# Adding expert rows into token sums in DRAM by indirect transfers, instead of gathering them at the end

### Which function is being tuned?

```python
aff = sigmoid(h @ wa)                       # (B, S, 16)
topk_p, topk_i = top_k(aff, 2)
topk_p = topk_p / sum(topk_p, axis=-1, keepdims=True)
# expert: w2( gelu(g(h) + gb_) * (w1(h) + b1) ) + b2, hidden width 256
routed = sum over the token's two experts of topk_p * expert(h)
shared = sum over both shared experts of expert(h)
x = x + gb * (h + shared + routed)          # gb: |gb| >= 0.25, one row per sequence
```

### Which lines change?

Each row scattered to `xs_d` gets five more numbers (`EXT`): its destination row, its two experts and its two shares. In each block VectorE works out each row's share from them (`meta`), scales the result by it on the way out of PSUM, and Pool adds the 128 rows to `acc_d` in DRAM with an indirect transfer with addition (`place`), at the token's row (padding rows go to rows of their own). An addition is issued only when the one before has landed, as two blocks can hold rows of the same token. `acc_d` starts as the token's sum divided by the gate: the residual is multiplied by a reciprocal row, and shared outputs are added without the gate. At the end `acc_d` is loaded with plain loads, multiplied by the gate and stored. The queues are exchanged: Pool loads the block's rows, SyncE loads the weights. The diff, cut to its core:

```diff
--- before
+++ after
@@ Kernel, second norm @@
-        self.xs_d = d("xs_d", [NBLK * PB, D], F32)
-        self.y_d = d("y_d", [NBLK * PB, D], F32)
+        self.xs_d = d("xs_d", [NBLK * PB, RW], F32)
+        self.acc_d = d("acc_d", [B * S + NBLK * PB, D], F32)
...
-        tiles(t, t, row(3), ALU.mult, ch.sem)
+        tiles(x, x, row(3), ALU.mult, ch.sem)
@@ stage_ffn, SyncE @@
                 def keep(b):
                     sp.wait_ge(base_ok, b * TB + TB)
-                    sp.dma_start(K.sum_d[b].rearrange("t p n -> p t n"), bt[:, :, :]).then_inc(bt_out, 16)
+                    sp.dma_start(K.acc_d[b * S:(b + 1) * S].rearrange("(t p) n -> p t n", p=P), bt[:, :, :]).then_inc(bt_out, 16)
...
-                def store(k, v):
-                    sp.wait_ge(yo_ok, k + 1)
-                    sp.dma_start(K.y_d[bass.ds(k * PB, PB), :], yo[:, v]).then_inc(y_out[v], 16)
...
+                def expert(e, i, s):
+
+                    sp.wait_ge(oo, sp.value_load(lead[0:1, bass.ds(e - 2, 1)], min_val=1, max_val=NBLK))
+                    sp.sem_inc(step_p, 1)
+                    sp.dma_start(ring1[:, s].rearrange("p c s n -> p (c s n)").bitcast(F32),
+                                 K.w1s_d[bass.ds(e, 1)].rearrange("a p c s n -> (a p) (c s n)")).then_inc(rw_in[s], 16)
...
                 for v in range(2):
-                    sp.wait_ge(y_out[v], 16 * ((NBLK - v + 1) // 2) + 16)
...
+                    sp.wait_ge(y_out[v], 16 * ((NBLK - v + 1) // 2))
+                for b in range(B):
+                    sp.dma_start(got[:, b * TB:(b + 1) * TB] if b < LAST else N.x[:, :, :], K.acc_d[b * S:(b + 1) * S].rearrange("(t p) n -> p t n", p=P)
+                                 ).then_inc(a_in[b], 16)
@@ GpSimd @@
-                for i, t in enumerate(turns):
...
-                    for k in range(TOP):
-                        pool.indirect_dma_start(out=got[:, n * TOP + k], out_offset=None, in_=K.y_d,
...
+                def load_x(k, u):
+                    pool.dma_start(xg[:, u], K.xs_d[bass.ds(k * PB, PB), :]).then_inc(x_in[u], 16)
+
+                def place(v, u):
+                    pool.indirect_dma_start(out=K.acc_d, out_offset=bass.IndirectOffsetOnAxis(ap=dest[:, u:u + 1], axis=0),
+                                            in_=yo[:, v], in_offset=None, compute_op=ALU.add).then_inc(y_out[v], 16)
...
+                def step(j, u):
+                    k = j * XS + u
+                    if left(j, u, XS):
+                        pool.wait_ge(meta_ok, k + 1)
+                        pool.sem_inc(step_q, 1)
+                        load_x(k + XS, u)
+                    if past(j, u, 1):
+                        pool.wait_ge(yo_ok, k)
+                        if past(j, u, 2):
+                            pool.wait_ge(y_out[u % 2], 16 * (j * 2 + u // 2))
+                        pool.sem_inc(step_q, 1)
+                        place((u + 1) % 2, (u + 3) % XS)
@@ VectorE @@
-                    tt_(ys[:, t % 2], po[:, t % 2], gb, ALU.mult).then_inc(so_ok, 1)
-                    dve.wait_ge(so_ok, n + 1)
-                    tt_(dst, dst, ys[:, t % 2], ALU.add).then_inc(base_ok, 1)
+                    tt_(dst, po[:, t % 2], dst, ALU.add).then_inc(base_ok, 1)
...
+                def meta(k, u):
+
+                    info = lambda i, n: xg[:, u, D + i:D + i + n]
+                    tt_(own[:, u, 0:2], info(1, 2), mine[:, bass.ds(k, 1)].broadcast_to([P, 2]), ALU.is_equal).then_inc(mch, 1)
+                    v.tensor_copy(dest[:, u:u + 1], info(0, 1))
+                    dve.wait_ge(mch, k * 2 + 1)
+                    tt_(own[:, u, 2:4], own[:, u, 0:2], info(3, 2), ALU.mult).then_inc(mch, 1)
+                    dve.wait_ge(mch, k * 2 + 2)
+                    tt_(own[:, u, 2:3], own[:, u, 2:3], own[:, u, 3:4], ALU.add).then_inc(meta_ok, 1)
+
+                def rows(k, j, u, fresh):
                     dve.wait_ge(oo, k + 1)
-                    dve.wait_ge(y_out[u % 2], j)
-                    v.tensor_copy(yo[:, u % 2], po[:, u % 2]).then_inc(yo_ok, 1)
+                    dve.wait_ge(meta_ok, k + 1)
+                    if not fresh:
+                        dve.wait_ge(y_out[u % 2], j)
+                    v.tensor_scalar(yo[:, u % 2], po[:, u % 2], own[:, u % XS, 2:3], None, ALU.mult).then_inc(yo_ok, 1)
...
+                def scaled(ts):
+                    for t in ts:
...
+                        tt_(done(t), done(t) if t >= LAST * TB else got[:, t], gb4[:, t // TB], ALU.mult).then_inc(o_ok, 1)
```

More of the change, by code:

```diff
@@ L36 @@
 VECS = 6
+EXT = 5
+RW = D + EXT
 class Chain:
@@ L253, in stage_front @@
         cr = lambda b: cr_ if b < FEW else A.cv
-        wcst = N.h[:, :, :].rearrange("p a n -> p (a n)")[:, 0:DC * NC].rearrange("p (c n) -> p c n", c=DC)
+        wcst = N.h_w[:, :, :].rearrange("p a n -> p (a n)")[:, 0:DC * NC].rearrange("p (c n) -> p c n", c=DC)
         wst = qs[:, :, :, :].bitcast(F32).rearrange("p a b n -> p (a b n)").rearrange("p (c n) -> p c n", c=DC)
@@ L331, in store_mod @@
                 sp.wait_ge(mod_ok, v - 1)
-                sp.dma_start(K.mod_d[:, v * D:(v + 1) * D], W.mrow[:, v % 2]).then_inc(mod_out[v % 2], 16)
+                if v < 5:
+                    sp.dma_start(K.mod_d[:, v * D:(v + 1) * D], W.mrow[:, v % 2]).then_inc(mod_out[v % 2], 16)
+                else:
+                    sp.dma_start(K.mod_d[:, 0:D], W.mrow[:, v % 2]).then_inc(mod_out[v % 2], 16)
+                    sp.dma_start(K.mod_d[:, v * D:(v + 1) * D], W.msgn[:, :]).then_inc(mod_out[v % 2], 16)
             sp.dma_start(K.ident[:, :], K.ins["c_const"][0]).then_inc(const_in, 16)
@@ L377, in sync @@
                 sp.wait_ge(out_s[u], 32 * (H // 2))
-                sp.wait_ge(mod_out[u], 16 * (len(MODS) // 2))
+                sp.wait_ge(mod_out[u], 16 * (len(MODS) // 2 + u))
             for i in range(2):
@@ L560, in mod_row @@
                     ch.after(nc.vector.tensor_tensor(m, m, W.msgn[:, :], ALU.mult))
+                if v == 5:
+                    ch.after(nc.vector.reciprocal(W.msgn[:, :], m))
                 dve.sem_inc(mod_ok, 1)
@@ L784, in __init__ @@
         self.t = sb("n_t", [P, TB, D], F32)
-        self.h = sb("n_h", [P, TB, D], F32)
-        self.rows = sb("n_rows", [P, 4, D], F32)
+        self.h_w = sb("n_h", [P, TB, RW], F32)
+        self.rows_w = sb("n_rows", [P, 4, RW], F32)
+        self.h, self.rows = self.h_w[:, :, 0:D], self.rows_w[:, :, 0:D]
         self.b2 = sb("n_b2", [P, D], F32)
@@ L799, in sems @@
         self.h2_out, self.base_out, self.xs_zero = s("n_h2_out"), s("n_base_out"), s("n_xs_zero")
+        self.named = s("n_named")
     def prepare(self, pool):
@@ L803, in prepare @@
         self.chain = Chain(pool, self.pch)
-        self.chain.after(nc.gpsimd.memset(self.h[:, :, :], 0.0))
+        self.chain.after(nc.gpsimd.memset(self.h_w[:, :, :], 0.0))
+        for t in range(TB):
+            pool.dma_start(self.h_w[:, t, D:D + 1], self.K.ins["c_row"]).then_inc(self.named, 16)
+        self.chain.after(nc.gpsimd.memset(self.h_w[:, :, D + 1:D + 3], -1.0))
+        pool.wait_ge(self.named, 16 * TB)
+        for t in range(TB):
+            self.chain.after(nc.gpsimd.tensor_scalar(self.h_w[:, t, D:D + 1], self.h_w[:, t, D:D + 1], float(B * S + t * P),
+                                                     None, ALU.add))
         nc.gpsimd.memset(self.acc[:, :, :], 0.0).then_inc(self.acc_used, 1)
@@ L814, in load @@
         pool.dma_start(self.x[:, :, :], K.ins["L0_attn_x"][b].rearrange("(t p) n -> p t n", p=P)).then_inc(self.loaded, 16)
-        pool.dma_start(self.rows[:, :, :].rearrange("p v n -> p (v n)"),
-                       K.mod_d[b:b + 1, 2 * D:6 * D].broadcast_to([P, 4 * D])).then_inc(self.loaded, 16)
+        pool.dma_start(self.rows[:, :, :], K.mod_d[b:b + 1, 2 * D:6 * D].broadcast_to([P, 4 * D]).rearrange("p (v n) -> p v n", v=4)
+                       ).then_inc(self.loaded, 16)
     def steps(self, pool, b, n, base, freed=None, ready=None):
@@ L1079, in _ @@
                     pool.wait_ge(pv, 4 + r // TB)
-                    pool.dma_start(K.xs_d[r * P:(r + n) * P].rearrange("(t p) n -> p t n", p=P), N.h[:, 0:n]).then_inc(N.xs_zero, 16)
+                    if r:
+                        pool.wait_ge(N.xs_zero, 16 * (r // TB))
+                        N.chain.after(nc.gpsimd.tensor_scalar(N.h_w[:, :, D:D + 1], N.h_w[:, :, D:D + 1], float(TB * P), None, ALU.add))
+                    pool.dma_start(K.xs_d[r * P:(r + n) * P].rearrange("(t p) n -> p t n", p=P), N.h_w[:, 0:n]).then_inc(N.xs_zero, 16)
                 pool.wait_ge(N.xs_zero, 16 * (-(-NBLK // TB)))
@@ L1340, in stage_ffn @@
     XS = 4
-    NA = 8
     NS = E + E * E + NBLK + P
@@ L1359, in stage_ffn @@
         with ExitStack() as own:
-            hx = sb("s_hx", [P, 2, TB, D], F32, own)
+            hx = sb("s_hx", [P, 2, TB, RW], F32, own)
         with ExitStack() as own:
@@ L1364, in stage_ffn @@
             bs = sb("s_bs", [P, 2, 2 * F], F32R, own)
```

(200 more changed lines are left out.)

13 lines of the change are left out of this document (removed).

### What does the profiler show before the change?

How to read it: one execution, slowest core, us unless ns; L and a number is a source line. 1 busy time by engine, 2 the same in 40 slices (tenths; PEclk the granted TensorE clock), 3 DMA queues, 4 the chain that set the end, 5 groups by cost and what they waited for, 6 DMA issues and landing times. The chain is left out here.

```text
span 1448.0 us, 23314 instructions
## 1 busy us (share of the span) xinstructions
PE 1360.0 (94%) x7060; PEld 1143.6 (79%) x7060; DVE 831.2 (57%) x1710; ACT 671.7 (46%) x1551; POOL 384.8 (27%) x309
## 2 busy tenths in 40 slices
PE   6999987999999999999999999997999998999993
PEld 3666776888888888888888888886877787887872
DVE  5787754655666666656766566654463443443448
ACT  3243325666666566666667666652312222332322
POOL 0343462100003090030830305505644000000035
PEclk9999999999999999999999999997999999999997
DMA  9999867998887669776799766846458588888258
GB/s 291 377 382 350 302 249 249 352 320 304 299 317 256 221 224 313 237 280 228 276 360 352 244 200 223 292 175 246 153 197 325 189 333 299 326 305 316 94 160 276
DMA packets 172842, 394.21 MB, mean 272 GB/s; under 512 B 23848, under 2 KB 81260, under 8 KB 160736
## 3 DMA queue, kind: packets, MB, share of 16 engines
q1 hardware_dynamic: 155520, 297.04, 59.2%
q0 software_dynamic: 17248, 96.22, 17.8%
HBM read 245.84 MB, written 146.83 MB: 271 GB/s over the span
## 5 line engine op out<-in xcount | busy, mean ns | idle before, releaser
L1112 ACT ACTIVATE a_pr<-a_pr,a_stat 128x128 f32<-128x128 f32 (+3 forms) x256 | 141.9, 555 | 114.6 <-DVE a_stat L1185 114.3
L1282 PEld LDWEIGHTS a_psY<-a_pT,a_cv 128*128 128x128 f32 x768 | 124.2, 189 | 15.7 <-issue 2.1
L1282 PE MATMUL a_psY<-a_pT,a_cv 128*128 128x256 f32 (+2 forms) x768 | 134.7, 324 | 1.9 <-DVE a_pT L1204 1.9
L1185 DVE CUSTOM_DVE_ANT_0 a_pr<-a_psS,f_mask 128x128 f32<-128x128 f32 (+3 forms) x256 | 114.5, 485 | 29.5 <-PE a_psS L1270 28.9
L1118 ACT ACTIVATE a_pr<-a_pr,a_stat 128x128 f32<-128x128 f32 (+3 forms) x256 | 122.2, 549 | 0.0
L1128 ACT ACTIVATE a_oT<-a_psY 128x512 fp32r<-128x512 f32 x64 | 38.2, 597 | 153.1 <-PE a_psY L1282 153.1
L102 PE MATMUL a_psX<-a_hT,a_wqk 128*128 128x512 f32 (+1 forms) x256 | 101.0, 395 | 8.0 <-issue 4.2
L1215 DVE TENSOR_TENSOR n_acc<-a_psZ,n_acc 128x512 f32<-128x512 f32 x125 | 86.4, 691 | 35.5 <-PE a_psZ L104 34.0
L1199 DVE TENSOR_TENSOR a_oT<-a_psY,a_oT 128x512 fp32r<-128x512 f32 x64 | 44.2, 691 | 106.9 <-ACT a_oT L1128 106.9
L103 PE MATMUL a_psX<-a_hT,a_wqk 128*128 128x512 f32 (+1 forms) x256 | 101.3, 396 | 0.0
L104 PE MATMUL a_psX<-a_hT,a_wqk 128*128 128x512 f32 (+1 forms) x256 | 101.2, 395 | 0.0
(11 more groups left out here) (311 smaller groups left out, 3436.6 us busy)
## 6 DMA issues: line engine op xcount, KB each, us to landing
w1s_d<-a_ws SPq DMA_DIRECT2D x72, 512.0 KB, 3.6
a_wqk<-wqk_d SPq DMA_DIRECT2D x64, 512.0 KB, 4.8
a_mh<-mhl_d SPq DMA_DIRECT2D x32, 1024.0 KB, 6.1
s_ring<-w1s_d POOLq DMA_DIRECT2D x13, 2048.0 KB, 8.9
w2s_d<-a_ws SPq DMA_DIRECT2D x72, 256.0 KB, 4.2
qpe_d<-p_qs SPq DMA_DIRECT2D x16, 1024.0 KB, 5.1
a_rw<-in_L_ffn_rw SPq DMA_DIRECT2D x128, 128.0 KB, 3.7
a_qpe<-qpe_d SPq DMA_DIRECT2D x64, 256.0 KB, 3.3
```

Source lines behind the costliest of these rows:

```text
L1112: nc.scalar.activation(pr[i], pr[i], ACT.Exp, bias=nmax[:, i:i + 1], scale=-1.0, accum_out=rsum[:, i:i + 1]).then_inc(ex, 1)
L1185: nc.vector.tensor_tensor_reduce(out=pr[i], in0=score[i][:, 0:w], in1=mask[:, S - w:S], scale=-1.0, scalar=3e38, op0=ALU.add, op1=ALU.min, ...
L1282: m = nc.tensor.matmul(psY[:, q0:S], cv[:, j, cs], pT[:, ps, o:o + w], start=n == 0, stop=n == 11)
```

### How long did it take before?

| what | value |
|---|---|
| median of 3 runs | 1444.1 us (1444.09 to 1450.53) |
| the profiled execution | 1449.62 us, span 1448.0 us |
| PE busy | 1360.0 us (94%) |
| VectorE busy | 831.2 us (57%) |
| ScalarE busy | 671.7 us (46%) |
| Pool busy | 384.8 us (27%) |
| DMA traffic | 394.21 MB, mean 272 GB/s |
| last 48 us, in two halves of 24 us: PE busy | 20.85 us, 4.77 us |
| the same, DMA share | 0.89, 0.73 |

### Did it help?

The kernel now needs 5.2% more time.

The changed kernel takes 1522.46 us (median of 10 runs) against 1449.01 us (10 runs of the kernel before): a ratio of 1.052, 95% interval 1.0489 to 1.0551. It is slower by 5%, some 73 us.

What follows compares the result with a forecast made beforehand. The last 60 us were held bound by the combine after the expert blocks; with PE as the end, 14 us less (1434 in place of 1448), reduced by labels and a longer start to net 12: 1432 us, range 1426 to 1466.

Steps and rivals of the forecast that it cites:

- What the tail gains: Behind the block loop: gathers, scaling and two of three VectorE passes leave; end near 1434 in place of 1448, 14 us less.
- What the loop costs: In the block loop: one addition in flight must take under 5.2 us in all, or blocks stretch; called close.
- the danger: In each block: a plain store, 3.8 us to landing, becomes an indirect addition, about 1 us issuing, each waiting for the last.
- a little quicker: In the block loop: a lone addition against the spreading's crowded indirect scatters, which landed 5.3 us after issue.
- the condition: In the block loop: one addition in flight must take under 5.2 us in all, or the blocks stretch.
- The price for the other side: In the loop: additions 6.1 us start to start, 0.9 us over, 47 blocks add 42 us, about 1474 us; slower 0.33.
- the weights have slack: In the block loop: given beside the quicker lone addition as support for additions keeping within 5.2 us; no size given.
- two result tiles and two PSUM tiles: In the block loop: they soak up single late additions, not a higher mean.
- Ahead of the loop: Before the blocks: about 1 us of labels ahead of the spreading and a slightly longer start, turning 14 us into net 12.

### Why was the prediction wrong?

It forecast 1432 us, 12 us faster than the kernel before. The measured time is 1522.46 us, 73 us slower.

**Main cause.** Each indirect addition waits until the one before has landed, and its round trip is longer than a block. PE comes to a block about every 5.2 us. An addition with quiet DMA engines takes 5.68 us from start to start (mean of 33 distances). One that meets an expert's 3 MB of weights takes 11.2 us (mean of 13, one per expert loaded in the loop). Together 33 x 5.68 + 13 x 11.2 = 333 us for 46 distances, 7.24 us each, and that is the pace of the loop: 336.1 us in place of 258.5. Against 5.2 us a block, the quiet excess is 46 x 0.48 = 22 us and the bursts add 13 x 5.5 = 72 us (estimates from these distances). With the wait taken away (additions to four buffers in turn, up to two in flight) the kernel took 1449.7 us; with overwriting scatters in place of additions but the wait kept, 1457.3 us; with neither wait nor addition, 1432.0 us; with a third of the weight bytes in the loop and all else kept, 1469.0 us.

- **What the tail gains: right.** The prediction said that dropping the 32 gathers and two of three VectorE passes makes PE the end and takes 14 us off. The stretch behind the loop fell from 57.6 to 44.8 us, 12.8 less, and the last matmul ends the chain. The kernel with neither addition nor wait took 1432.0 us, the very time forecast, but partly by luck: behind its loop it gained 15.2 us, its loop was 5.9 us shorter, which the prediction did not have, and its start cost more than forecast (see the last point).
- **What the loop costs: the step that failed.** The prediction named the danger, a round trip over 5.2 us, and even priced it, at 6.1 us and 1474 us. It then held a lone addition to be "a little quicker" than the crowded scatters of the spreading, landing 5.3 us after issue, and made no loss the likeliest case. But the condition asked for issue and landing together to be under 5.2 us, and a landing of 5.3 us made only a little shorter already fails it; the figures at hand pointed to a small loss. A quiet addition did land a little quicker (4.9 us in the median), and still its round trip was 5.68 us. That the transfer adds in place of overwriting was given no price: it lands no sooner than 4.3 us after issue where the overwriting scatter lands after 2.7 us, Pool is busy 1.6 us with it against 1.0 us, and the scatter's quiet round trip, 3.6 us, would have met the condition. The price for the other side also used one round trip for all blocks, 6.1 us, where 7.24 us was measured, and its 1474 us stood outside the prediction's own range, which ended at 1466.
- **The weights' slack was mistaken for the additions' slack.** The prediction said "the weights have slack". In the changed kernel they have: PE waits 0.5 us in all ahead of its gate matmuls. In the kernel before they had little: two blocks came 10.7 and 9.7 us after the last one in place of 5.2, with PE waiting for weights in each (3.6 us until 1224.7, 2.5 us until 1324.1). The addition in flight beside them has none: 3 MB arrive in one burst, on DMA engines that the profile gives as 0.97 to 1.03 busy from 1273 to 1281 us, and the addition issued at 1271.12 is followed by the next at 1282.41. The average DMA share in the loop, 0.70 after and 0.69 before, says nothing of that. This is the larger part of the loss: cutting the weight bytes to a third gave back 53.5 us.
- **Buffers soak up lateness only if there is something to catch up with.** The prediction relied on two result tiles and two PSUM tiles for single late ones, and said that a higher mean is not soaked up. The second holds, the first only in part. With overwriting scatters the late round trips were 9.2 us and the quiet ones 3.6 us, and the kernel still lost 25 us to the wait; with additions the quiet ones are over 5.2 us, and it lost 73.
- **Ahead of the loop: too small.** Forecast was about 1 us and a slightly longer start, 2 us in all; the loop began 8.2 us later in the profiled execution. Some 2 us of that came from the attention stage, which was already later in that execution. The rest belongs to the change: from the last issue of the weight stores in the attention stage to the loop it is 162.0 us before, 167.9 us in the changed kernel and 166.3 to 168.4 us in the four other kernels that carry its start, 4.3 to 6.4 us more. What it is made of was not tested. The trace shows the 1 MB store of the last batch's sums issued ahead of the small constant loads on SyncE, and VectorE waiting 5.4 us for a constant table where it had waited 0.9.

Were additions to the same sums let go in flight together, the loop could overlap them. That was not tried with one buffer, as two blocks can hold rows of the same token. The Trainium skill, page "DMA: Bandwidth & Descriptors", section "Rules for kernel authors", says that an accumulating DMA reads its destination and writes it later with nothing holding the bytes in between, and asks to wait for the earlier DMA's semaphore. No run here shows a lost update; what the runs show is the price of that wait, 72.8 us (1522.5 us with it, 1449.7 us without it into four buffers).

### What carries over to other kernels?

A transfer that must wait for the one before is not priced by bytes or by the average DMA share, but by its round trip (issue, landing, wake-up) against the period of the loop, and both its quiet value and its value in the worst burst are needed. If the quiet value is above the period (5.68 against 5.2 us here), buffers cannot help; if it is below (3.6 us), bursts are caught up in part. So look at distances from start to start, not at the median landing (4.9 us here, which looked harmless), or give each update in flight a sum of its own, if bringing them together later is cheap enough.

### What was not expected of the hardware?

- An indirect addition of 128 rows of 2 KB costs more than an indirect scatter of the same rows in three places: Pool 1.60 against 1.00 us, earliest landing 4.3 against 2.7 us, and DMA engine time. From 1180 to 1380 us the software queue (Pool's) used 41.3% of 16 engines with additions and up to two in flight, and 26.2% with scatters one at a time, at the same 35 transfers and 34 and 35 row loads; that is an estimate of 0.151 x 200 / 35 = 0.86 us of all 16 engines more for each addition. The queue lines of the two kernels, the adding one first:

```profile
q0 software_dynamic: 7840, 18.44, 41.3%
```

```profile
q0 software_dynamic: 5591, 18.41, 26.2%
```

- The bytes are the same (18.4 MB), the packets are not: (7840 - 5591) / 35 = 64 more for each addition. Over the whole execution it is (22112 - 19104) / 47 = 64.
- PE's granted clock was lower behind stalls: in the loop it was 0.99 before and 0.89 after, with stretches at 0.50 (the 1.2 GHz level), as from 1265 to 1271 us, where PE started again after a wait of 3.5 us. PE was busy 278.8 us in the loop in place of 249.5, for the same 1217 matmuls. At the same level, from 1474.5 to 1476.5 us, the chain of waits shows matmuls 0.43 us apart, and 0.23 us from 1477 us on, at a granted clock of 1.00. In the stretch at 1265 us the slow clock cost nothing that shows: VectorE still waited 2.99 us for an addition at its end. What the lower clock cost over the whole loop was not measured by itself.
